# Expert tiles filled by the first half of the tokens run while the last chunk is still being routed; products and rows take other places inside a chunk

### What does this kernel compute?

```python
x = x + scan_layer(layernorm(x))        # x is 2 x 2048 x 256
x = x + moe_layer(layernorm(x))

def scan_layer(x, ...):                 # N = 16 states for each of D = 256 features
    B_t, C_t = x @ W_B.T, x @ W_C.T
    dt = softplus((x @ W_dt1.T) @ W_dt2.T + b_dt2)
    A_bar = exp(dt[..., None] * A)
    B_bar = (A_bar - 1) / (A + 1e-8) * x[..., None] * B_t[:, :, None, :]
    # h = A_bar[t] * h + B_bar[t];  y[t] = sum over n of h * C_t
    return selective_scan(A_bar, B_bar, C_t) + D_skip * x

def moe_layer(x, ...):                  # 8 experts, hidden width 1024, one expert per token
    e = argmax(softmax(x @ Wr + br))
    return gelu(x @ W1[e] + b1[e]) @ W2[e] + b2[e]
```

### Which lines change?

The first 9 tiles (`SURE`) are now tiles that the tokens of the first four chunks alone fill; their table and lists are made inside the last chunk, their rows gathered from there, and the first hidden product is put ahead of the last four `add_y`. The last chunk's norm, routing, lists and the table of the other 30 tiles are spread over the first five tiles, which are unrolled with seven more. The batch rows are walked one after the other. Weights are loaded in pieces, the lower ones in the first two chunks from the queue that also spreads C, and 24 pieces of W2 (256 KB each) when each ring buffer has been read for the last time. Inside a chunk the u products move to the end, the rows of the chunk before are finished behind items 4 and 5, and `add_y` goes ahead of `make_w` in the steps whose W bank VectorE holds. As many items as before go to VectorE (37 pairs of 128), other ones. The running counts are scanned instead of added tile by tile, and the busy-keeping products are gone. The core of the diff:

```diff
-VECTOR_N = [(1, 3, 5, 7, 9, 12)] + [(0, 6, 9, 12)] * 5 + [(0, 3, 6, 9, 11, 13), (0, 3, 6, 9, 13)]
+VECTOR_N = [(1, 3, 5, 8, 11, 13)] + [(1, 5, 8, 11)] * 5 + [(1, 3, 5, 8, 11, 13), (1, 4, 7, 10, 13)]
...
+SURE = -(-(BATCHES[0][1] * TC - E * (P - 1)) // P)
+HEAD = 12
+LEVELS = BATCHES[0][1] * TI
...
+LATE = (("xnr0", NQ - 1), ("xnr1", NQ - 1), ("route", NQ - 1), ("rank", NQ - 1), ("lists", 1))
 
 
 def hops(q):
 
-    at = {0: ("cbt", q), 2: ("u01", q), 3: ("u23", q)}
     if q + 1 < NQ:
-        at |= {4: ("xn0", q + 1), 5: ("xn1", q + 1), 6: ("bcd", q + 1), 8: ("dt2_0", q + 1), 11: ("brow", q + 1),
-               12: ("dt2_1", q + 1), 14: ("vlast", q + 1)}
-    if q:
-        at |= {7: ("xnr0", q - 1)}
-        at |= {9: ("xnr1", q - 1), 13: ("route", q - 1)} if q + 1 < NQ else {8: ("xnr1", q - 1), 10: ("route", q - 1)}
-    if q == 5:
-        at |= {15: ("rank", 3)}
-    if q == NQ - 1:
-        at |= {14: ("rank", 6)}
+        at = {1: ("cbt", q), 3: ("xn0", q + 1), 4: ("xn1", q + 1), 5: ("bcd", q + 1), 6: ("brow", q + 1),
+              7: ("dt2_0", q + 1), 10: ("dt2_1", q + 1), 13: ("u01", q), 14: ("u23", q), 15: ("vlast", q + 1)}
+        if q:
+            at |= {8: ("xnr0", q - 1), 9: ("xnr1", q - 1), 11: ("route", q - 1)}
+        if q == 6:
+            at |= {0: ("rank", 3)}
+    else:
+        at = {1: ("cbt", q), 3: ("u01", q), 4: ("u23", q), 7: ("xnr0", q - 1), 8: ("xnr1", q - 1), 9: ("route", q - 1),
+              11: ("lists", 0), 15: ("rank", 6)}
...
+    for t in range(HEAD):
+        step(t, t % 4, t // 4)
+    with eng.Fori(HEAD // 4, MT // 4) as r:
...
+        ring_at = (E // 4) * KH * D
+        band_at = (NR - 1) * TI * BAND
...
+                    if q == NQ - 1 and n == 13:
+                        load_lists(0)
+                    if 0 <= N * q + n - NB < 20:
...
+                        load_weights(N * q + n - NB)
+
+            def load_weights(i):
+
+                if i == 0:
+                    eng.wait_ge(s_varx, 1)
+                if i < KD * E:
+                    h, e = i % KD, i // KD
+                    eng.dma_start(w1_sb[:, h, e * H:(e + 1) * H], w1[:, h, e * H:(e + 1) * H]).then_inc(s_w, 16)
+                else:
+                    a = (i - KD * E) * H
+                    eng.dma_start(w2_sb[:, a:a + H], w2[:, a:a + H]).then_inc(s_w2a, 16)
...
+            def refill_rings():
+
+                end = ITEMS * NQ
+                for g in range(end - 2 * NHC, end + 4):
+                    if g == end - NA - 3:
+                        eng.wait_ge(s_wv, end)
+                        eng.dma_start(b2_sb[:, 0:band_at], b2[:, 0:band_at]).then_inc(s_b2, 16)
+                    if end - NA <= g < end:
+                        eng.wait_ge(s_h, g + 1)
+                        refill(AT + g % NA)
+                    if g < end and g % KD and g // KD + NB >= N * NQ and CT + g // KD % NB < RINGS:
+                        wait(eng, s_hc, vector_before(g + 1))
+                        wait(eng, s_Cs, pool_before(g + 1))
+                        refill(CT + g // KD % NB)
+                    if g < end and pooled(g) and pool_before(g) + NH >= POOL_BEFORE[-1]:
+                        eng.wait_ge(s_hcp, pool_before(g) + 1)
+                        refill(HB + pool_before(g) % NH)
+                    if 0 <= g - 4 - (end - NHC):
+                        eng.wait_ge(s_y, g - 4 + 1)
+                        refill(HC + (g - 4) % NHC)
...
-            eng.wait_ge(s_y, ITEMS * NQ)
-            eng.wait_ge(s_hl, POOL_BEFORE[-1] // KD - 1)
-            eng.dma_start(w1_sb[:, 1, late_at:], w1[:, 1, late_at:]).then_inc(s_w, 16)
-            eng.dma_start(w2_sb[:, ring_at:], w2[:, ring_at:]).then_inc(s_w2b, 16)
-            eng.dma_start(b2_sb[:, :], b2).then_inc(s_b2, 16)
-
-            eng.wait_ge(s_scat, 16 * TI * NQ)
-            eng.dma_start(lists_in.rearrange("p (a c) -> p a c", c=P),
-                          lists.rearrange("(a p c) o -> p a (c o)", p=P, c=P)).then_inc(s_lists, 16)
+            refill_rings()
+            store_rows(NQ - 1)
+            load_lists(1)
...
+                    if last and n > 12:
+                        gather(n - 13, n - 13, 0)
+                        b1_copy(n - 13, n - 13)
...
+                if isinstance(t, int) and t < 3:
+                    if t == 0:
+                        eng.wait_ge(s_lists, 16)
+                    enlist(1, range(16 + 4 * t, 20 + 4 * t))
                 put(t, u)
+                if isinstance(t, int) and t == 2:
+                    enlist(2, range(28, NT))
...
+            eng.wait_ge(s_ids, 1)
+            eng.wait_ge(s_w, 16 * KD * E)
+            eng.wait_ge(s_wv, ITEMS * (NQ - 1))
+            e0 = eng.value_load(tile_eu[0:1, 0:1], min_val=0, max_val=E - 1)
+            for h in range(KD):
+                ins = eng.activation(w1c[0][h], w1_sb[:, h, bass.ds(e0 * H, H)], ACT.Copy)
+            ins.then_inc(s_w1c0, 1)
...
+                if isinstance(t, int) and t == 1:
+                    norm2(NQ - 1, range(TI))
+                    for name in ("xnr0", "xnr1"):
+                        evac(name, NQ - 1)
+                if isinstance(t, int) and t == 2:
+                    softmax_exp(NQ - 1)
...
-                    make_w(KD * m + 4)
-                    if n in at:
-                        fill(*at[n])
-                    make_w(KD * m + 5)
-                    add_y(KD * m - 4)
-                    add_y(KD * m - 3)
+                    if n < 2 or n in VECTOR_N[q]:
+                        add_y(KD * m - 4)
+                        add_y(KD * m - 3)
+                        if n in at:
+                            fill(*at[n])
+                        make_w(KD * m + 4)
+                        make_w(KD * m + 5)
+                    else:
+                        make_w(KD * m + 4)
+                        if n in at:
+                            fill(*at[n])
+                        make_w(KD * m + 5)
+                        add_y(KD * m - 4)
+                        add_y(KD * m - 3)
...
-            for g in range(ITEMS * NQ - 4, ITEMS * NQ):
-                add_y(g)
-            for name, q in TAIL:
-                fill(name, q)
-
-            eng.wait_ge(s_lists, 16)
-            eng.wait_ge(s_slot, len(BATCHES))
-            for i in range(E * CAP // P):
-                mm = eng.transpose(misc[0][:, i * P:(i + 1) * P], lists_in[:, i * P:(i + 1) * P], ident)
-            mm.then_inc(s_lt, 1)
...
-            keep_busy(48)
-            eng.wait_ge(s_table, 1)
-            turn_x(0, 0, 0)
             hidden(0, 0)
-            turn_x(1, 1, 0)
-            eng.wait_ge(s_w2a, 16)
-            eng.wait_ge(s_w2b, 16)
+            for g in range(ITEMS * NQ - 4, ITEMS * NQ):
+                add_y(g)
 
             def step(t, u, r):
                 if not (isinstance(t, int) and t + 1 >= MT):
                     hidden(t + 1, (u + 1) % 4)
                 if not (isinstance(t, int) and t + 2 >= MT):
                     turn_x(t + 2, (u + 2) % 4, r + (u + 2) // 4)
+                if isinstance(t, int) and t == 1:
+                    fill("xnr1", NQ - 1)
                 outputs(t, u)
+                if isinstance(t, int) and t == 0:
+                    fill("xnr0", NQ - 1)
+                if isinstance(t, int) and t == 1:
+                    fill("route", NQ - 1)
+                if isinstance(t, int) and t == 2:
+                    fill("rank", NQ - 1)
+                if isinstance(t, int) and t == 4:
+                    fill("lists", 1)
...
-                    if (j, gap) in ((5, 1), (7, 1)):
-                        u_times_x(q, (j - 5) // 2)
-                    if not last and (j, gap) in ((22, 0), (29, 1)):
-                        dt_add(q + 1, int(j == 29))
                     if not first:
-                        if j == 4:
-                            finish_rows(q - 1, gap)
-                        if (j, gap) in ((5, 0), (6, 0)):
-                            ln2_stats(j - 5, q - 1)
-                        if (j, gap) == (7, 0):
+                        if (j, gap) in ((4, 1), (5, 1)):
+                            finish_rows(q - 1, j - 4)
+                        if (j, gap) in ((6, 1), (7, 1)):
+                            ln2_stats(j - 6, q - 1)
+                        if (j, gap) == (8, 1):
                             aggregate(1, q - 1)
-                        if (j, gap) == ((22, 0) if last else (28, 0)):
+                        if (j, gap) == ((23, 0) if last else (26, 0)):
                             logits(q - 1)
-                    if q == 5 and (j, gap) == (22, 1):
-                        choose(0, ("dt2_0", 6))
-                    if q == 6 and j < 2:
-                        first_tile = 8 * j + 4 * gap
-                        count_tiles(0, range(first_tile, first_tile + 4))
-                        if first_tile == 12:
-                            place_tokens(0)
+                    if not last and (j, gap) in ((20, 0), (27, 0)):
```

(154 more changed lines are left out.)

256 lines of the change are left out of this document (138 added, 118 removed).

### What did one profiled run look like?

One profiled execution on the slowest core, in us unless ns is written; L12 is line 12 of the kernel. 1 busy time (PEld: TensorE's weight loads), 2 busy tenths in 40 slices (PEclk: granted clock), 3 DMA queues, 4 the chain that ended last, 5 costly groups with the idle time before them and its releaser, 6 DMA issues. The chain is left out here.

```text
span 902.6 us, 17310 instructions
## 1 busy us (share of the span) xinstructions
PE 762.4 (84%) x5560; PEld 703.8 (78%) x5561; DVE 553.4 (61%) x892; ACT 455.9 (51%) x939; POOL 532.7 (59%) x677
## 2 busy tenths in 40 slices
PE   3898999998998999877996942059999999999993
PEld 1787889898897888866895942059999999999993
DVE  7686898897988979876877863013333433333330
ACT  4646787787786877744764621003333333333331
POOL 3586798797987988765885974022333333333321
PEclk9888999999999999986997975559999999999997
DMA  8295232243332332321431309830111111111100
GB/s 272 81 397 211 94 120 85 69 131 105 107 106 72 118 107 90 99 71 36 126 76 36 95 0 144 188 93 24 54 54 48 42 46 55 49 42 46 42 13 1
DMA packets 38336, 82.26 MB, mean 91 GB/s; under 512 B 5624, under 2 KB 13693, under 8 KB 37504
## 3 DMA queue, kind: packets, MB, share of 16 engines
q1 hardware_dynamic: 31824, 58.36, 23.3%
q0 software_dynamic: 6016, 12.61, 4.7%
q10 hardware_dynamic: 432, 10.49, 2.8%
HBM read 70.28 MB, written 13.91 MB: 93 GB/s over the span
## 5 line engine op out<-in xcount | busy, mean ns | idle before, releaser
L506 POOL TENSOR_TENSOR w_sb<-w_sb,Csb 128x512 f32<-128x512 f32 x182 | 231.9, 1274 | 91.0 <-DVE w_sb L993 78.9
L826 PE MATMUL WW<-b_sb,xin 128*128 128x129 f32 (+1 forms) x1536 | 219.0, 290 | 44.8 <-DVE w_sb L1012 29.1
L826 PEld LDWEIGHTS WW<-b_sb,xin 128*128 128x128 f32 x1536 | 199.0, 202 | 71.8 <-issue 31.8
L993 DVE TENSOR_TENSOR_SCAN w_sb<-WW,hlast,w_sb 128x512 f32<-128x512 f32 x182 | 227.0, 1271 | 11.0 <-PE WW L826 5.8
L663 ACT ACTIVATE w_sb<-dt,negA 128x512 f32<-128x512 f32 x256 | 176.7, 711 | 40.9 <-PE misc L790 17.6
L917 PE MATMUL misc<-w_sb,dt 128*128 x624 | 141.0, 379 | 0.0
L844 PE MATMUL YY<-sm,w_sb 128*128 128x128 f32 x1024 | 138.6, 281 | 0.0
L917 PEld LDWEIGHTS misc<-w_sb,dt 128*128 128x128 f32 x624 | 115.6, 190 | 14.1
L739 ACT ACTIVATE dt<-WW,b1c 128x128 f32<-128x128 f32 x160 | 45.6, 368 | 151.9 <-PE WW L906 151.9
L844 PEld LDWEIGHTS YY<-sm,w_sb 128*128 128x128 f32 x1024 | 121.7, 146 | 0.0
L568 POOL DMA_INDIRECT y_out<-mag,gcol x39 | 45.3, 1162 | 104.6 <-DVE mag L1242 104.6
(11 more groups left out here) (140 smaller groups left out, 1023.8 us busy)
## 6 DMA issues: line engine op xcount, KB each, us to landing
w_sb<-c_rows SPq DMA_DIRECT2D x86, 256.0 KB
Cb<-c_rows SPq DMA_DIRECT2D x42, 256.0 KB
w_sb<-w_in ACTq DMA_DIRECT2D x2, 4096.0 KB, 21.4
token_rows<-row SPq DMA_DIRECT2D x8, 1024.0 KB
xin<-x_in SPq DMA_DIRECT2D x8, 512.0 KB, 4.0
w_sb<-w_in SPq DMA_DIRECT2D x1, 4096.0 KB, 49.0
w_sb<-x_in SPq DMA_DIRECT2D x7, 512.0 KB, 8.6
w_sb<-w_in ACTq DMA_DIRECT2D x1, 2048.0 KB, 20.0
```

The source lines that it names most:

```text
L506: eng.tensor_tensor(hc[g % NHC], hb_of(g), Csb[i % NCS][:, :], ALU.mult).then_inc(s_hcp, 1)
L826: mm = eng.matmul(bank_of_w[:, i * P:i * P + width], x_rows[:, i, h * P:(h + 1) * P], bands[m % NR][:, i, 0:width], start=(i == 0), stop=( ...
L993: eng.tensor_tensor_scan(hb_of(g) if pooled(g) else bank[g % NW], bank[g % NW], A[g % NA], hlast[q % B][:, h * N + n:h * N + n + 1], ALU.a ...
```

### How fast was the old version?

| | before |
|---|---|
| median of 3 executions | 905.6 us (904.29 to 907.56) |
| profiled execution | 904.39 us, span 902.6 us |
| granted TensorE clock, mean of the span | 0.915 |
| TensorE busy / VectorE / ScalarE / GpSimd | 762.4 / 553.4 / 455.9 / 532.7 us |
| from 540 to 600 us: TensorE busy, granted clock | 10.88 of 60 us, 0.51 |
| from 600 to 900 us: TensorE busy, granted clock | 286.09 of 300 us, 0.97 |
| load of the upper half of W2 behind the scan: size, issue to landing | 4096 KB, 49.0 us |

### Did it help?

Run time went down by 9.1%.

The changed kernel takes 824.55 us (median of 4 executions, 822.74 to 825.88) against 906.58 us of the kernel before, measured beside it (also 4 executions): a ratio of 0.9094, 95% interval 0.9062 to 0.9126. The profiled execution took 825.35 us, span 823.6 us, mean granted TensorE clock 0.959 (0.915 before).

The account below looks back on a forecast made before the run. TensorE's near-idle gap between scan and expert tiles and its waits in the scan were taken to count. 905.6 us less 59 net for the gap (69 less what is given back) and 15 for the scan gave 831.6 us, range 812 to 850.

Parts of the forecast that it names:

- The scan: TensorE's waits for W banks and VectorE's scans: two y products fill many of the longer ones, 15 us gained, not 46.
- The gap: Between scan and expert tiles: first output product at 545 us against 614.26, needing only the first four chunks' lists; 69 us.
- What is given back: Last chunk's small products between the first five tiles, about 6 us of TensorE, plus some 4 us of waits between gelus.
- The tiles' pace: The expert tiles behind the scan: the 39 tiles keep their pace.
- The rival that the moved work only moves the gap: Weights delay C spreads, late W2 and lists crowd, tiles 0 and 9 wait; about 915 us, chance of slower 0.03.

### Why was the prediction right in its sum and wrong in two terms?

The time lay in the range (832 us forecast, 824.6 measured), but two terms missed by about 30 us each, in opposite directions. That the sum came within 8 us all the same is luck.

**The scan, forecast 15 us, measured 42.7 us.** The step that failed was the limit that I set: VectorE and GpSimd were called nearly as full as TensorE, so that most of TensorE's waits for a W bank would stay, 15 us gained of 46. From 30 us to the end of the scan VectorE was busy 418.1 and GpSimd 402.4 of 501 us before, which is 83 and 80% (TensorE 90%); in the changed kernel it is 410.9 and 403.5 of 458 us, 90 and 88%. So there was room. The rows, first before and then changed (us, busy us and count of TensorE, its weight loads, VectorE, ScalarE and GpSimd, granted clock, share of the DMA engines, GB/s):

```profile
30.00:531.00 501.00, 450.09 (x3470) 413.37 (x3467) 418.12 (x565) 348.09 (x593) 402.42 (x471) 0.94 0.33 107
```

```profile
30.00:488.00 458.00, 436.06 (x3502) 404.97 (x3502) 410.87 (x558) 354.40 (x603) 403.46 (x461) 0.98 0.47 132
```

Two y products also take 1.0 us and not the 2 us that I gave them.

With the y products put back behind the products for w, the scan ends 25.3 us later and the kernel takes 847.7 us, so this one order of work is the largest part. It does two things, of which I saw only the first: against the kernel with y put back, TensorE's waits for W banks go from 32.2 to 13.1 us, and VectorE's waits for the last y products of a chunk from 17.8 to 1.1 us. The places of the small products, with the order of the batch rows, bring another 16.9 us when the rest of the scan's changes is undone, the loads in pieces 6.0 us, and the new items on VectorE nothing that can be measured. The clock has a share inside these parts: the mean granted clock in the scan went from 0.94 to 0.98, and TensorE's busy time fell by 14 us (450.1 to 436.1) although the first hidden product is in it. It does not come from adding y ahead, since with y put back the clock was 0.98 as well.

**The gap, forecast 69 us, measured 77.7 us.** Right in mechanism: the first tiles need only the lists of the first four chunks, and the first output product came 5.3 us after the last y product in place of 83.0 us. I had put the first output product 13.8 us behind the last y product, to wait for the 24 late pieces of W2; TensorE waited 1.5 us there, for a gelu. Ahead of the first hidden product it waited 5.3 us for the first gathered rows, a wait that I had not counted and that falls inside the scan.

**What is given back, forecast 10 us, measured 41 us.** The step that failed was that the other tiles' lists "have five tiles of time". They have, and the tenth tile did not stall; but the 16 scatters that make these lists share a queue with the stores and gathers of the first tiles. With the scatters left out, the time from the first output product to the end fell by 32 us (329.7 to 297.7 us) and the kernel took 791.9 us. The remaining 9 us, against the 288.3 us of the kernel before, fit the 10 us forecast for the small products between the tiles and the waits around them; these were not measured one by one.

**The tiles' pace, forecast unchanged:** so it was behind the first tiles; a tile took 7.25 us in both kernels, and from 558 to 823 us TensorE was busy 250 of 265 us.

**The main cause of the 82 us** is the shorter scan, and in it the y products that go ahead of the products for w; it is not the overlap that names the change. With the overlap undone and all else kept, the kernel took 829.1 us, still 7.9% faster than the kernel before beside it (ratio 0.9213 against 0.9094). In the profiles the 79.0 us divide like this. The scan is 47.9 us shorter (its last y product ends at 531.2 us before and at 483.4 us with the overlap undone, where no hidden product stands ahead of it), 25 us of it from adding y ahead of w. Another 29.0 us are a shorter gap (83.0 to 54.0 us) that stays when routing comes first again; the tiles behind it take 1.4 us more. The remaining 3.5 us are the overlap: it starts the first output product 43.5 us earlier, and the tiles then take 40.0 us longer, 32 us of them for the scatters between them. By the ratios the overlap is worth 11 us, with about 5 us of uncertainty.

The shorter gap itself was only read from the traces. From the first of the last 16 scatters to the read of the lists it took 59.8 us before (DMA engines 83% busy with late weights from 532 to 592 us) and 32.4 us with the overlap undone (16% busy from 490 to 526 us), which is 27 us for as many scatters: 6 us because the last one was issued later after the first, 21 us from its issue to the landing (34.25 against 12.94 us). From there to the first output product it took 22.1 us before and 12.4 us there, where the first three gathers were already made. Against these, the first scatter came 1.1 us behind the last y product before and 9.2 us there. That the late weights slowed the scatters is the likely cause of the 21 us; it was not run apart.

The rival that the moved work only moves the gap was close for the overlap and wrong for the whole: the DMA engines were 20% busy in the first tiles, so the late weights did not crowd the lists there; the lists and the tiles' own rows crowded each other.

### What carries over to other kernels?

Before moving work beside a pipeline, list the queues that it shares with the pipeline's own transfers, not only the engines: 16 small scatters between the first tiles cost 32 us here without using TensorE at all. Where an engine issues in order, put work that is ready ahead of work whose buffer is still held; here that was worth 25 us in the scan with not one instruction fewer. And an overlap is priced by undoing it alone: the one that this change is named after brought about 4 us of 79 by the profiles, and 11 us of 82, give or take 5, by the ratios.

### What did the runs show of the hardware?

A scatter of 128 words of 4 bytes costs time on GpSimd's queue out of proportion to its bytes. With routing put first, GpSimd issued one every 1.27 us, but 16 in a row took 32.4 us until all had landed, 2.0 us each. The Trainium skill, page "DMA: Bandwidth & Descriptors", section "Anatomy of one DMA — SWDGE (gpsimd) path", puts the fixed part of a DMA on this path at about 2.0 us whatever its size. The 2.0 us each agree with that number if one scatter goes behind the other; no run shows a single one landing by itself. Beside the late weights of the kernel before (DMA engines 83% busy) 16 took 59.8 us, 3.7 us each. The same page, section "SWDGE vs HWDGE vs iDMA", says that only one queue is allocated for this path; the store of the first tile, which held GpSimd for 12.0 us from its issue behind four scatters and for 3.2 us with the scatters left out, agrees with that.

In the changed kernel four scatters and a store between the tiles took 17.1 us from the first issue (494.95 us) to the landing (512.0 us), which is 3.6 us for a scatter if the store took the 2.7 us of its median. Why they are slower there than the 2.0 us in a row stays open; the DMA engines were 20% busy in that stretch.

The granted clock followed TensorE's idle time: with routing put first it was 0.50 in the gap from 490 to 526 us (TensorE busy 6.0 of 36 us), the lower of its two levels, and 0.99 from 537 us on. In the first tiles of the changed kernel (494 to 558 us) the mean was 0.81, and 0.95 with the scatters left out, so the waits for rows cost clock beside the time waited.
